# Second layer's attention: one unit of eight takes the linear term of the leaky ReLU from an fp32 product on TensorE, and four of eight go through ScalarE

## The chip, the cores and the metric

The kernel runs on one core of one Trainium2 chip. The metric is the device time of one execution in microseconds; the runs shown give 1908.71 us as the median of three (1907.74 to 1912.02). The core has a matrix engine (TensorE, PE in the profile, with its weight loads as PEld), a vector engine (VectorE, DVE), a scalar engine (ScalarE, ACT), GpSimd (POOL) and SyncE (SP), whose queue issues the DMAs here. They run side by side and meet at semaphores. SBUF is the on-chip memory of 128 partitions, PSUM the accumulator memory that TensorE writes.

## The reference, cut to what matters

Four graph layers follow one another. The change touches the third of them in order, called layer 2 (`L2`) in the code: a graph attention with 8 heads over 2048 nodes.

```python
h = (x @ W.T).reshape(n, H, D)                     # H = 8 heads, D = 16
a_src = jnp.einsum('nhd,hd->nh', h, attn_src)
a_dst = jnp.einsum('nhd,hd->nh', h, attn_dst)
attn = a_src[:, None, :] + a_dst[None, :, :]
attn = attn + adj_matrix[:, :, None] * edge_W[:, 0] + edge_b
mask = (adj_matrix > 0)[:, :, None]
attn = jnp.where(mask, attn, -jnp.inf)
attn = jnp.where(attn >= 0, attn, ALPHA * attn)    # leaky ReLU, ALPHA = 0.2
attn = jax.nn.softmax(attn, axis=1)
h_out = jnp.einsum('ijh,jhd->ihd', attn, h)
```

Per head that is a 2048 x 2048 matrix of logits, a leaky ReLU, an exponential and a product with the values.

## The kernel before, in words

`layer2_attend` holds the logits with the source j on the 128 partitions and the target i along the row. A **unit** is one block of 128 sources, one half (1024) of the targets and one head; a head has 16 blocks x 2 halves = 32 units (`UNITS`), the layer 256 (`NU`). Unit g of the text is the one with index g; two units, an even and an odd one, make a block G, here called a **pair**. Each unit passes through these steps:

- `logits(g)` on VectorE writes X, a ring of XR = 4 tiles of 128x1024 fp32. It reads the adjacency in SBUF (`adjT`) and `ND`, a row of the head copied to all partitions.
- `leaky(g)` writes the leaky ReLU into one of PR = 3 PSUM tiles (`ps`). A ScalarE unit does it there with a Prelu (line 1511). A VectorE unit does it in two halves: its logits (line 1545) are max(a + cj, nd), and line 1554 adds the linear term, a times a factor of the head, and writes the sum to PSUM.
- `shift(g)` on TensorE adds in place, with four bf16 products of 512 columns, the row maxima (line 1463) and the mask (line 1466, from `BT`, a ring of two tiles that SP's queue fills, 512 KB each).
- `exps(g)` on ScalarE writes E, a ring of ER = 3 tiles: line 1522 for a ScalarE unit, line 1520, with a bias and a scale per partition, for a VectorE unit.
- `weigh(G)` on TensorE takes both units of a pair at once: four fp32 products of 32 columns' weights, side by side in the array (line 1477), into `acc`.

The program orders are written out by hand, and each engine works through its own in order. ScalarE: `leaky(g+2)`, then `exps(g)`. TensorE: `shift(g+1)`, and behind it, for odd g, `weigh` of the pair that ends with g; so the shift of an odd unit g+1 stands behind the weigh of the pair before it. VectorE: `logits(g)`, then `leaky(g-1)`. `leaky(g)` waits for `exps(g-3)`, since it writes the same PSUM tile. SP loads a mask once both shifts of the pair two before are done.

Which unit goes where is the table `LEAKY_ON_VECTOR`: of eight units in a row (here an **octet**; 32 of them) those at places 2, 5 and 7 are VectorE's. At a head's fifth unit VectorE copies the head's sums out of `acc` (`copy_sums`, line 1561), and the first weigh of the next head waits for that.

Of the kernel before, what the change touches and what calls it, by code (L numbers as in the profile page):

```python
# [18 lines left out]
ALU = mybir.AluOpType  # L19
# [4 lines left out]
ds = bass.ds  # L24

P = 128
# [3 lines left out]
CH = 512  # L30
# [8 lines left out]
H2 = 8  # L39
# [1070 lines left out]
HALF = N // 2  # L1110
BCR = 2 * DS
WEAK = 1e-20
UNITS = 2 * NB
# [281 lines left out]
def layer2_attend(k, of_heads, V, ad, rows, nd_rows, hout, pick, cj, bj):  # L1395


    with ExitStack() as ctx:
        LEAKY_ON_VECTOR = (0, 0, 1, 0, 0, 1, 0, 1)
        PR, XR, ER, BR = 3, 4, 3, 2  # L1400
        NU = H2 * UNITS
        ND0 = k.sb(ctx, "l2_ND", [P, N])
        ND = (ND0[:, :], k.x[:, :, :].rearrange("p b f -> p (b f)"))
# [2 lines left out]
        BT = k.sb(ctx, "l2_BT", [P, BR, N], BF16)  # L1406
        sums = k.sb(ctx, "l2_sums", [P, CH])
        rden = k.sb(ctx, "l2_rden", [P, NB])
        names = ("zeroed", "logits", "leaky_act", "leaky_vec", "shifted", "exp", "weighed", "acc_copied", "turned_back", "rden", "head_out")
        s_z, s_x, s_la, s_lv, s_add, s_e, s_pv, s_ac, s_tb, s_rd, s_ho = (k.sem("l2a_" + n) for n in names)  # L1410
        s_as = [k.sem("l2a_nd_rows%d" % n) for n in range(2)]
        s_bt = [k.sem("l2a_mask%d" % n) for n in range(BR)]
        on_vector = [g % len(LEAKY_ON_VECTOR) in [n for n, on in enumerate(LEAKY_ON_VECTOR) if on] for g in range(NU)]
        vec_before = [sum(on_vector[:g]) for g in range(NU + 1)]

        def of(g):
# [10 lines left out]
        with k.block() as block, ExitStack() as pctx:  # L1427
            ps = k.ps(pctx, "l2_ps", [P, PR, 2, CH])
# [3 lines left out]
            @block.sync  # L1432
            def _(sp):
                for h in range(2):
                    sp.dma_start(ND[h], nd_rows[h].partition_broadcast(P)).then_inc(s_as[h], 16)
                for G in range(H2 * NB):
                    h, jb = divmod(G, NB)
                    if jb == 8 and 1 <= h < H2 - 1:
                        sp.wait_ge(s_x, UNITS * h)
                        sp.wait_ge(s_as[(h + 1) % 2], 16 * ((h + 1) // 2))  # L1440
                        sp.dma_start(ND[(h + 1) % 2], nd_rows[h + 1].partition_broadcast(P)).then_inc(s_as[(h + 1) % 2], 16)
                    if G >= BR:
                        sp.wait_ge(s_add, 2 * (G - BR + 1))
                        sp.wait_ge(s_bt[G % BR], 16 * (G // BR))
                    sp.dma_start(BT[:, G % BR, :], k.masks[jb]).then_inc(s_bt[G % BR], 16)

            @block.tensor
            def _(pe):
                for n in range(PR):
                    for q in range(2):  # L1450
                        mm = pe.matmul(ps[:, n, q, :], k.zeros[:, 0:P], k.zeros[:, :], start=True, stop=False, skip_group_check=True)
                mm.then_inc(s_z, 1)
                pe.matmul(acc[:, :], k.zeros[:, 0:P], k.zeros[:, :], start=True, stop=False, skip_group_check=True).then_inc(s_z, 1)

                def shift(g):
                    h, jb, half = of(g)
                    G = g // 2
                    wait_leaky(pe, g)
                    if half == 0:
                        pe.wait_ge(s_bt[G % BR], 16 * (G // BR + 1))  # L1460
                    for q in range(2):
                        i = ds(half * HALF + q * CH, CH)
                        pe.matmul(ps[:, g % PR, q, :], (pick if on_vector[g] else k.ident_b)[:, ds(h, 1)].broadcast_to([P, P]), rows[:, i], start=False, stop=False, skip_group_check=True)  # L1463
                    for q in range(2):
                        i = ds(half * HALF + q * CH, CH)
                        mm = pe.matmul(ps[:, g % PR, q, :], k.ident_b[:, :], BT[:, G % BR, i], start=False, stop=False, skip_group_check=True)  # L1466
                    mm.then_inc(s_add, 1)

                def weigh(G):
                    h, jb = divmod(G, NB)  # L1470
                    pe.wait_ge(s_e, 2 * G + 2)
                    if G == 0:
                        pe.wait_ge(s_z, 2)
                    if jb == 0 and h:
                        pe.wait_ge(s_ac, h)
                    for c in range(4):
                        mm = pe.matmul(acc[ds(c * 32, 32), :], V[:, ds((jb * H2 + h) * VW, 32)], E[:, (2 * G + c // 2) % ER, ds(c % 2 * CH, CH)],  # L1477
                                       start=jb == 0, stop=jb == NB - 1, skip_group_check=True, tile_position=(0, c * 32))
                    mm.then_inc(s_pv, 1)

                def turn_back(h):
                    pe.wait_ge(s_ac, h + 1)
                    if h:
                        pe.wait_ge(s_ho, h)
                    for b in range(4):
                        mm = pe.transpose(back[:, b, :], sums[:, ds(b * P, P)], k.ident[:, :])
                    mm.then_inc(s_tb, 1)

                shift(0)
                for g in range(NU):  # L1490
                    if g + 1 < NU:
                        shift(g + 1)
                    if g % 2:
                        weigh(g // 2)
                    if g % UNITS == 8 and g > UNITS:
                        turn_back(g // UNITS - 1)
                turn_back(H2 - 1)

            @block.scalar
            def _(act):  # L1500
                act.preload_act_table(ACT.Exp)
                act.wait_ge(s_z, 1)

                def leaky(g):
                    h, jb, half = of(g)
                    if on_vector[g]:
                        return
                    act.wait_ge(s_x, g + 1)
                    if g >= PR:
                        act.wait_ge(s_e, g - PR + 1)  # L1510
                    act.activation(ps[:, g % PR, :, :].rearrange("p q c -> p (q c)"), X[:, g % XR, :], ACT.Prelu, bias=ad[:, jb, h:h + 1], scale=of_heads["edge"][:, h:h + 1], alpha=0.2).then_inc(s_la, 1)  # L1511

                def exps(g):
                    act.wait_ge(s_add, g + 1)
                    if g >= ER:
                        act.wait_ge(s_pv, (g - ER) // 2 + 1)
                    h, jb, half = of(g)
                    src = ps[:, g % PR, :, :].rearrange("p q c -> p (q c)")
                    if on_vector[g]:
                        act.activation(E[:, g % ER, :], src, ACT.Exp, bias=bj[:, jb, h:h + 1], scale=of_heads["scale"][:, h:h + 1]).then_inc(s_e, 1)  # L1520
                    else:
                        act.activation(E[:, g % ER, :], src, ACT.Exp).then_inc(s_e, 1)  # L1522

                leaky(0)
                leaky(1)
                for g in range(NU):
                    if g + 2 < NU:
                        leaky(g + 2)
                    exps(g)

            @block.vector
            def _(v):
                v.wait_ge(s_z, 1)

                def logits(g):
                    h, jb, half = of(g)
                    if g % UNITS == 0:
                        v.wait_ge(s_as[h % 2], 16 * (h // 2 + 1))
                    if g == 2 * (NB - 2):
                        v.wait_ge(k.s_again, 16)  # L1540
                    if g >= XR:
                        wait_leaky(v, g - XR)
                    a, nd = k.adj_rows(jb, half * HALF, HALF), ND[h % 2][:, ds(half * HALF, HALF)]
                    if on_vector[g]:
                        v.scalar_tensor_tensor(X[:, g % XR, :], a, cj[:, jb, h:h + 1], nd, ALU.add, ALU.max).then_inc(s_x, 1)
                    else:
                        v.tensor_tensor(X[:, g % XR, :], a, nd, ALU.subtract).then_inc(s_x, 1)  # L1547

                def leaky(g):
                    h, jb, half = of(g)  # L1550
                    v.wait_ge(s_x, g + 1)
                    if g >= PR:
                        v.wait_ge(s_e, g - PR + 1)
                    v.scalar_tensor_tensor(ps[:, g % PR, :, :].rearrange("p q c -> p (q c)"), k.adj_rows(jb, half * HALF, HALF), of_heads["linear"][:, h:h + 1],  # L1554
                                           X[:, g % XR, :], ALU.mult, ALU.add).then_inc(s_lv, 1)

# [25 lines left out]
                if on_vector[NU - 1]:  # L1582
                    leaky(NU - 1)
# [980 lines left out]
```

## Time and profile before

| what | value |
|---|---|
| median of 3 runs | 1908.71 us |
| the profiled execution's own time | 1913.94 us |
| its span | 1912.1 us |
| mean granted TensorE clock | 0.94 of full |
| attention of layer 2 | 784 to 1263 us of the span |

The span is what the profiler saw of the execution; the rest of its own time, 1.8 us, lies around it. A timeline row gives the start, the duration, engine, line, operation, output<-inputs, and in brackets how long the engine was idle before it and what released it. The profile shows an fp32 product as two records of 512 columns. Durations of neighbours on one engine overlap a little, so the distance from start to start is what an instruction costs in a row.

### The profile page before, as it was taken

Reading aid. Unit: us, or ns where it says so; the run is one execution under the profiler, and the core shown is the slowest. Engines: PE = TensorE matmul, PEld = TensorE weight load, DVE = VectorE, ACT = ScalarE, POOL = GpSimd, SP = SyncE. Lnnn points to the kernel's source line nnn. Section 1 sums busy time; section 2 is a strip of 40 time slices with the busy share of each in tenths; the row PEclk is TensorE's granted clock in tenths of the full one; section 3 lists DMA queues with packets and bytes.
Section 4 is the critical chain, followed back from the end, with each engine's and each line's share of the span. In section 5 each row is a group of like instructions: output and inputs, shape, how many; then the busy total and the mean of one; then the engine's idle time right before and its main releaser. Section 6 shows DMA issues by size and latency. Waiting matters only on the chain. (4 is left out here: it accounts for less than half of the span.)

```text
span 1912.1 us, 19907 instructions
## 1 busy us (share of the span) xinstructions
PE 1514.6 (79%) x6700; PEld 619.0 (32%) x6700; DVE 1433.3 (75%) x1659; ACT 1228.5 (64%) x1424; POOL 214.7 (11%) x112
## 2 busy tenths in 40 slices
PE   5998868776678886588888788857977679999985
PEld 3664323332232223222222222224532233434332
DVE  4335379989749999788989988966756758787863
ACT  6666656664459995599999999952128724444432
POOL 0000048867200000000000000010002000000000
PEclk9999989999989998799999999986989979999998
DMA  7205422222222220344444444423446335555531
GB/s 276 102 1 200 182 61 70 65 67 69 66 89 88 88 88 23 132 143 166 161 164 160 144 165 165 143 72 114 175 164 200 99 110 176 159 171 166 174 101 44
DMA packets 83036, 239.24 MB, mean 125 GB/s; under 512 B 10531, under 2 KB 14766, under 8 KB 79086
## 3 DMA queue, kind: packets, MB, share of 16 engines
q1 hardware_dynamic: 82934, 237.96, 37.0%
q8 instruction: 54, 0.88, 0.2%
q14 instruction: 48, 0.39, 0.1%
HBM read 201.03 MB, written 36.90 MB: 124 GB/s over the span
## 5 line engine op out<-in xcount | busy, mean ns | idle before, releaser
L1511 ACT ACTIVATE l_ps<-l_X,l_ad,l_per_head 128x1024 f32<-128x1024 f32 x160 | 193.6, 1210 | 20.1 <-DVE l_X L1547 4.8
L2283 PE MATMUL l_acc<-l_W,l_hW 128*128 128x512 f32 x384 | 187.7, 612 | 12.5 <-DVE l_W L2423 6.1
L2372 ACT ACTIVATE l_U<-l_ps,l_e 128x1024 f32<-128x1024 f32 x96 | 106.9, 1114 | 138.7 <-PE l_ps L2272 138.7
L1477 PE MATMUL l_acc<-l_E,l_V 128*32 128x512 f32 x1024 | 136.4, 604 | 63.5 <-ACT l_E L1520 44.2
L1304 ACT ACTIVATE l_t<-l_masked,l_ad 128x1024 bf16<-128x1024 f32 x180 | 181.1, 1258 | 0.0
L977 DVE TENSOR_TENSOR_SCAN l_hs<-l_dA,l_state,l_dBu 128x512 f32<-128x512 f32 x128 | 157.1, 1270 | 19.5 <-ACT l_dA L899 9.8
L1522 ACT ACTIVATE l_E<-l_ps 128x1024 f32<-128x1024 f32 x160 | 161.3, 1008 | 9.4 <-PE l_ps L1466 9.4
L2423 DVE TENSOR_TENSOR l_W<-l_U,adjT 128x1024 f32<-128x1024 f32 x96 | 117.5, 1224 | 62.3 <-ACT l_U L2372 61.9
L1554 DVE SCALAR_TENSOR_TENSOR l_ps<-adjT,l_per_head,l_X 128x1024 f32<-128x1024 f32 x96 | 124.1, 1292 | 48.5 <-ACT l_E L1520 43.1
L714 POOL TENSOR_TENSOR l_dBu<-adjT,l_bc 128x1024 f32<-128x1024 f32 x64 | 150.4, 2356 | 66.0 <-DVE l_hs L977 51.2
L1466 PE MATMUL l_ps<-l_BT,ident_b 128*128 128x512 bf16 x512 | 152.9, 380 | 0.0
L783 PE MATMUL l_yp<-l_hs,ident 128*128 128x512 f32 x256 | 127.2, 621 | 3.2 <-DVE l_hs L984 3.2
L2415 DVE SCALAR_TENSOR_TENSOR l_ps<-l_mk,l_de,l_M 128x1024 f32<-128x1024 bf16 x96 | 123.6, 1288 | 6.1 <-ACT l_M L2358 4.4
L899 ACT ACTIVATE l_dA<-adjT,l_negA 128x512 f32<-128x512 f32 x128 | 86.0, 685 | 60.3 <-DVE l_hs L977 59.8
L1463 PE MATMUL l_ps<-l_rows,ident_b 128*128 128x512 bf16 x320 | 96.5, 383 | 30.4 <-DMA l_BT<-adj_masks 28.8
L1520 ACT ACTIVATE l_E<-l_ps,l_bj,l_per_head 128x1024 f32<-128x1024 f32 x96 | 114.3, 1191 | 1.6 <-PE l_ps L1466 1.6
L1329 DVE TENSOR_TENSOR l_R<-l_R,l_t 128x2048 bf16<-128x2048 bf16 x90 | 105.9, 1219 | 9.2 <-ACT l_t L1304 9.2
L1547 DVE TENSOR_TENSOR l_X<-adjT,l_ND 128x1024 f32<-128x1024 f32 x80 | 97.5, 1220 | 5.1 <-DMA l_ND<-l_nd_rows 5.1
L2283 PEld LDWEIGHTS l_acc<-l_W,l_hW 128*128 128x128 f32 x384 | 68.7, 191 | 89.4 <-issue 54.9
L1547 DVE TENSOR_TENSOR l_X<-adjT,x_nat 128x1024 f32<-128x1024 f32 x80 | 97.5, 1219 | 0.0
L319 DVE TENSOR_TENSOR l_P<-l_T,adjT 128x2048 f32<-128x2048 f32 x16 | 36.7, 2293 | 76.4 <-ACT l_T L369 76.4
L1662 POOL TENSOR_TENSOR l_z<-l_z,w_L_ln_g 128x512 f32<-128x512 f32 x4 | 5.2, 1299 | 785.5 <-ACT l_z L1633 785.5
(370 smaller groups left out, 2680.5 us busy)
## 6 DMA issues: line engine op xcount, KB each, us to landing
l_BT<-adj_masks SPq DMA_DIRECT2D x128, 512.0 KB, 3.3
l_mk<-l_masks SPq DMA_DIRECT2D x96, 512.0 KB, 3.6
adjT<-in_adjT SPq DMA_DIRECT2D x16, 1024.0 KB, 6.9
l_bc<-l_b_rows SPq DMA_DIRECT2D x64, 256.0 KB, 3.1
l_masks<-l_mk SPq DMA_DIRECT2D x32, 512.0 KB, 3.7
adj_bf<-l_adj_b SPq DMA_DIRECT2D x32, 256.0 KB, 2.0
adj_masks<-l_mask SPq DMA_DIRECT2D x16, 512.0 KB, 2.9
l_BT<-l_masks SPq DMA_DIRECT2D x16, 512.0 KB, 4.0
```

The source lines that it names most:

```text
L714: pool.tensor_tensor(dBu[:, g % 2, :, :], du[:, q % 2], row(bc[:, g % BR, :], CB), ALU.mult).then_inc(s_dBu, 1)
L783: mm = pe.matmul(yp[:, cb, :], k.ident[:, :], hs[:, g % HR, cb, :], start=False, stop=False, skip_group_check=True)
L977: v.tensor_tensor_scan(hs[:, g % HR, cb, :], dA[:, (CB * g + cb) % AR, :], dBu[:, g % 2, cb, :], state[:, g % DS, cb:cb + 1], ALU.mult, AL ...
L1304: act.activation(out, masked[:, h % 2, half, :, :].rearrange("p q c -> p (q c)"), ACT.Identity, bias=ad[:, jb, h:h + 1]).then_inc(s_t, 1)
L1466: mm = pe.matmul(ps[:, g % PR, q, :], k.ident_b[:, :], BT[:, G % BR, i], start=False, stop=False, skip_group_check=True)
L1477: mm = pe.matmul(acc[ds(c * 32, 32), :], V[:, ds((jb * H2 + h) * VW, 32)], E[:, (2 * G + c // 2) % ER, ds(c % 2 * CH, CH)], start=jb == 0, ...
L1511: act.activation(ps[:, g % PR, :, :].rearrange("p q c -> p (q c)"), X[:, g % XR, :], ACT.Prelu, bias=ad[:, jb, h:h + 1], scale=of_heads["e ...
L1522: act.activation(E[:, g % ER, :], src, ACT.Exp).then_inc(s_e, 1)
L1547: v.tensor_tensor(X[:, g % XR, :], a, nd, ALU.subtract).then_inc(s_x, 1)
L1554: v.scalar_tensor_tensor(ps[:, g % PR, :, :].rearrange("p q c -> p (q c)"), k.adj_rows(jb, half * HALF, HALF), of_heads["linear"][:, h:h + 1],
L2283: mm = pe.matmul(acc[:, q, :], hW[:, jb, :], W[:, g % 2, ds(q * CH, CH)], start=jb == 0, stop=jb == NB - 1, skip_group_check=True)
L2415: v.scalar_tensor_tensor(ps[:, g % 2, :, :].rearrange("p q c -> p (q c)"), mk[:, g % MR, 0, :], de[:, jb, h:h + 1], M[:, ds(half * HALF, H ...
```

## The change

The table now names three kinds. Places 0, 2, 4 and 6 of an octet are ScalarE's; 1, 3 and 7 are VectorE's; place 5 is of the new kind. There VectorE leaves out its logits and writes max(a + cj, nd) straight to PSUM (line 1566 after the change), and TensorE adds the linear term inside the shift: two fp32 products of 512 columns of `adjT` with `line[:, h, :]`, the identity scaled by the head's factor. `line` is made once by one VectorE instruction at the start of the block. The X ring has 3 tiles instead of 4. The exponential of the new kind is the one with bias and scale. The waits are counted anew, and SP's load of `ND` waits for one semaphore more.

```diff
-        LEAKY_ON_VECTOR = (0, 0, 1, 0, 0, 1, 0, 1)
-        PR, XR, ER, BR = 3, 4, 3, 2
+        ON_SCALAR, ON_VECTOR, ON_TENSOR = range(3)
+        KINDS = (ON_SCALAR, ON_VECTOR, ON_SCALAR, ON_VECTOR, ON_SCALAR, ON_TENSOR, ON_SCALAR, ON_VECTOR)
+        PR, XR, ER, BR = 3, 3, 3, 2
...
-        on_vector = [g % len(LEAKY_ON_VECTOR) in [n for n, on in enumerate(LEAKY_ON_VECTOR) if on] for g in range(NU)]
+        line = k.sb(ctx, "l2_line", [P, H2, P])
+        kind = [KINDS[g % len(KINDS)] for g in range(NU)]
+        on_vector = [n != ON_SCALAR for n in kind]
+        x_before = [sum(n != ON_TENSOR for n in kind[:g]) for g in range(NU + 1)]
...
-                        sp.wait_ge(s_x, UNITS * h)
+                        sp.wait_ge(s_x, x_before[UNITS * h])
+                        sp.wait_ge(s_lv, vec_before[UNITS * h])
...
+                    if kind[g] == ON_TENSOR:
+                        pe.wait_ge(s_li, 1)
+                        for q in range(2):
+                            pe.matmul(ps[:, g % PR, q, :], line[:, h, :], k.adj_rows(jb, half * HALF + q * CH, CH), start=False, stop=False, skip_group_check=True)
...
-                    act.wait_ge(s_x, g + 1)
+                    act.wait_ge(s_x, x_before[g + 1])
...
+                v.tensor_tensor(line[:, :, :], k.ident[:, :].unsqueeze(1).broadcast_to([P, H2, P]), of_heads["linear"].unsqueeze(2).broadcast_to([P, H2, P]), ALU.mult).then_inc(s_li, 1)
...
+                    if kind[g] == ON_TENSOR:
+                        return
...
-                    v.wait_ge(s_x, g + 1)
                     if g >= PR:
                         v.wait_ge(s_e, g - PR + 1)
+                    if kind[g] == ON_TENSOR:
+                        v.scalar_tensor_tensor(ps[:, g % PR, :, :].rearrange("p q c -> p (q c)"), k.adj_rows(jb, half * HALF, HALF), cj[:, jb, h:h + 1],
+                                               ND[h % 2][:, ds(half * HALF, HALF)], ALU.add, ALU.max).then_inc(s_lv, 1)
+                        return
+                    v.wait_ge(s_x, x_before[g + 1])
```

On TensorE, from the weigh of units 2 and 3 to the weigh of units 4 and 5 of the first octet; `l_pick` marks the shift of a unit that is not ScalarE's. Before:

```order
L1477 MATMUL l_acc<-l_E,l_V 32x512 x4
L1463 MATMUL l_ps<-l_rows,l_pick 128x512 x2
L1466 MATMUL l_ps<-l_BT,ident_b 128x512 x2
L1463 MATMUL l_ps<-l_rows,ident_b 128x512 x2
L1466 MATMUL l_ps<-l_BT,ident_b 128x512 x2
L1477 MATMUL l_acc<-l_E,l_V 32x512 x4
```

The same place after the change:

```order
L1486 MATMUL l_acc<-l_E,l_V 32x512 x4
L1468 MATMUL l_ps<-l_rows,l_pick 128x512 x2
L1472 MATMUL l_ps<-adjT,l_line 128x512 x2
L1475 MATMUL l_ps<-l_BT,ident_b 128x512 x2
L1468 MATMUL l_ps<-l_rows,ident_b 128x512 x2
L1475 MATMUL l_ps<-l_BT,ident_b 128x512 x2
L1486 MATMUL l_acc<-l_E,l_V 32x512 x4
```

The two fp32 products stand inside the shift of unit 5, behind the weigh of units 2 and 3; nothing else has moved here.

On ScalarE, from the exponential of unit 0 on, before (line 1511 is the Prelu, 1522 and 1520 are the exponentials of a ScalarE and of a VectorE unit):

```order
L1522 ACTIVATE l_E<-l_ps 128x1024
L1511 ACTIVATE l_ps<-l_X,l_ad,l_per_head 128x1024
L1522 ACTIVATE l_E<-l_ps 128x1024
L1511 ACTIVATE l_ps<-l_X,l_ad,l_per_head 128x1024
L1520 ACTIVATE l_E<-l_ps,l_bj,l_per_head 128x1024
L1522 ACTIVATE l_E<-l_ps 128x1024
L1511 ACTIVATE l_ps<-l_X,l_ad,l_per_head 128x1024
L1522 ACTIVATE l_E<-l_ps 128x1024
L1520 ACTIVATE l_E<-l_ps,l_bj,l_per_head 128x1024
L1511 ACTIVATE l_ps<-l_X,l_ad,l_per_head 128x1024
L1522 ACTIVATE l_E<-l_ps 128x1024
L1511 ACTIVATE l_ps<-l_X,l_ad,l_per_head 128x1024
```

After the change, from the same exponential (1520, 1531 and 1529 are the same three operations):

```order
L1531 ACTIVATE l_E<-l_ps 128x1024
L1529 ACTIVATE l_E<-l_ps,l_bj,l_per_head 128x1024
L1520 ACTIVATE l_ps<-l_X,l_ad,l_per_head 128x1024
L1531 ACTIVATE l_E<-l_ps 128x1024
L1529 ACTIVATE l_E<-l_ps,l_bj,l_per_head 128x1024
```

Before, an octet has 13 instructions in an irregular order; after, it has 12, four times Prelu, exponential, exponential with bias.

On VectorE, around unit 5 (1547 and 1545 are the logits of a ScalarE and of a VectorE unit, 1554 the linear term), before:

```order
L1545 SCALAR_TENSOR_TENSOR l_X<-adjT,l_cj,l_ND 128x1024
L1547 TENSOR_TENSOR l_X<-adjT,l_ND 128x1024
L1554 SCALAR_TENSOR_TENSOR l_ps<-adjT,l_per_head,l_X 128x1024
L1545 SCALAR_TENSOR_TENSOR l_X<-adjT,l_cj,l_ND 128x1024
L1547 TENSOR_TENSOR l_X<-adjT,l_ND 128x1024
```

and after, from the linear term of unit 3 on:

```order
L1570 SCALAR_TENSOR_TENSOR l_ps<-adjT,l_per_head,l_X 128x1024
L1559 TENSOR_TENSOR l_X<-adjT,l_ND 128x1024
L1566 SCALAR_TENSOR_TENSOR l_ps<-adjT,l_cj,l_ND 128x1024
L1557 SCALAR_TENSOR_TENSOR l_X<-adjT,l_cj,l_ND 128x1024
L1559 TENSOR_TENSOR l_X<-adjT,l_ND 128x1024
```

Unit 5 has one VectorE instruction instead of two. An octet has 11 VectorE instructions before and after: units 1, 3 and 7 have two each, the five others one.

## Rows read from the trace of the kernel before

**Rows 1.** Busy time in the attention (start:end, length; busy us and instructions per engine)

```profile
784.00:1263.00 479.00, 387.18 (x2076) 107.63 (x2076) 425.74 (x374) 451.16 (x416) 0.00 (x0) 0.99 0.46 154
```

**Rows 2.** Waits of ScalarE there (total us, times, longest)

```profile
ACT l_E L1522 <- PE l_ps L1466: 9.4, 10, 2.0
```

**Rows 3.** Timeline from unit 2's exponential to unit 8's Prelu (start, duration)

```profile
1000.97 1.19 ACT L1520 ACTIVATE l_E<-l_ps,l_bj,l_per_head 128x1024 f32<-128x1024 f32 x1
...
1002.06 1.02 ACT L1522 ACTIVATE l_E<-l_ps 128x1024 f32<-128x1024 f32 x1
...
1003.13 1.07 PE L1477 MATMUL l_acc<-l_E,l_V 128*32 128x512 f32 x8
1003.17 1.21 ACT L1511 ACTIVATE l_ps<-l_X,l_ad,l_per_head 128x1024 f32<-128x1024 f32 x1
1003.81 1.28 DVE L1545 SCALAR_TENSOR_TENSOR l_X<-adjT,l_cj,x_nat 128x1024 f32<-128x1024 f32 x1
1004.13 0.60 PE L1463 MATMUL l_ps<-l_rows,l_pick 128*128 128x512 bf16 x2
1004.32 1.01 ACT L1522 ACTIVATE l_E<-l_ps 128x1024 f32<-128x1024 f32 x1
1004.57 0.59 PE L1466 MATMUL l_ps<-l_BT,ident_b 128*128 128x512 bf16 x2
1005.01 1.22 DVE L1547 TENSOR_TENSOR l_X<-adjT,x_nat 128x1024 f32<-128x1024 f32 x1
1005.23 1.19 ACT L1520 ACTIVATE l_E<-l_ps,l_bj,l_per_head 128x1024 f32<-128x1024 f32 x1
...
1006.15 1.28 DVE L1554 SCALAR_TENSOR_TENSOR l_ps<-adjT,l_per_head,l_X 128x1024 f32<-128x1024 f32 x1
...
1006.51 1.21 ACT L1511 ACTIVATE l_ps<-l_X,l_ad,l_per_head 128x1024 f32<-128x1024 f32 x1
```

**Rows 4.** Timeline, exponentials of unit 0 of three octets in a row

```profile
1011.00 1.01 ACT L1522 ACTIVATE l_E<-l_ps 128x1024 f32<-128x1024 f32 x1
...
1025.52 1.01 ACT L1522 ACTIVATE l_E<-l_ps 128x1024 f32<-128x1024 f32 x1
...
1041.10 1.01 ACT L1522 ACTIVATE l_E<-l_ps 128x1024 f32<-128x1024 f32 x1
```

**Rows 5.** Timeline, last unit of the last head

```profile
1259.78 0.59 PE L1466 MATMUL l_ps<-l_BT,ident_b 128*128 128x512 bf16 x2
1260.41 1.21 ACT L1520 ACTIVATE l_E<-l_ps,l_bj,l_per_head 128x1024 f32<-128x1024 f32 x1 [1.14 <-PE l_ps L1466]
```

**Rows 6.** Timeline, two fp32 products between bf16 ones in layer 3

```profile
1700.63 1.88 PE L2283 MATMUL l_acc<-l_W,l_hW 128*128 128x512 f32 x4
...
1702.34 0.59 PE L2272 MATMUL l_ps<-l_mk,ident_b 128*128 128x512 bf16 x2
```

**Rows 7.** Timeline, start of the second head

```profile
850.86 0.68 DVE L1561 COPY l_sums<-l_acc 128x512 f32<-128x512 f32 x1
...
851.69 1.06 PE L1477 MATMUL l_acc<-l_E,l_V 128*32 128x512 f32 x8 [1.51 <-DVE l_sums L1561]
...
853.76 1.02 ACT L1522 ACTIVATE l_E<-l_ps 128x1024 f32<-128x1024 f32 x1 [0.95 <-PE l_ps L1466]
```

**Rows 8.** The mask loads of line 1445: all, and two of them by timeline

```profile
  PE l_ps L1463: 29.2, 60
...
DMA to landing us min/median/max: 3.2/3.3/8.4
...
864.93 0.32 SPq L1445 DMA_DIRECT2D l_BT<-adj_masks  x1
...
868.49 0.59 PE L1463 MATMUL l_ps<-l_rows,ident_b 128*128 128x512 bf16 x2 [0.32 <-DMA l_BT<-adj_masks]
...
949.36 0.32 SPq L1445 DMA_DIRECT2D l_BT<-adj_masks  x1
...
954.40 0.59 PE L1463 MATMUL l_ps<-l_rows,l_pick 128*128 128x512 bf16 x2 [0.39 <-DMA l_BT<-adj_masks]
```

More of the change, by code:

```diff
@@ L1408, in layer2_attend @@
         rden = k.sb(ctx, "l2_rden", [P, NB])
-        names = ("zeroed", "logits", "leaky_act", "leaky_vec", "shifted", "exp", "weighed", "acc_copied", "turned_back", "rden", "head_out")
-        s_z, s_x, s_la, s_lv, s_add, s_e, s_pv, s_ac, s_tb, s_rd, s_ho = (k.sem("l2a_" + n) for n in names)
+        names = ("line", "zeroed", "logits", "leaky_act", "leaky_vec", "shifted", "exp", "weighed", "acc_copied", "turned_back", "rden", "head_out")
+        s_li, s_z, s_x, s_la, s_lv, s_add, s_e, s_pv, s_ac, s_tb, s_rd, s_ho = (k.sem("l2a_" + n) for n in names)
         s_as = [k.sem("l2a_nd_rows%d" % n) for n in range(2)]
         s_bt = [k.sem("l2a_mask%d" % n) for n in range(BR)]
-        on_vector = [g % len(LEAKY_ON_VECTOR) in [n for n, on in enumerate(LEAKY_ON_VECTOR) if on] for g in range(NU)]
+        line = k.sb(ctx, "l2_line", [P, H2, P])
+        kind = [KINDS[g % len(KINDS)] for g in range(NU)]
+        on_vector = [n != ON_SCALAR for n in kind]
+        x_before = [sum(n != ON_TENSOR for n in kind[:g]) for g in range(NU + 1)]
         vec_before = [sum(on_vector[:g]) for g in range(NU + 1)]
```

## The prediction

> **What bounds the kernel now.** The change stays inside one stage, so I read first the busy times of that stage: in 479 us ScalarE is busy for 451, VectorE for 426, TensorE for 387 [rows 1]. ScalarE looks full, and its waits say the same: it waited for TensorE only 10 times, 9.4 us in all, in front of line 1522 [rows 2]. The timeline shows how it is full. From start to start [rows 3] an exponential before a Prelu takes 1003.17 - 1002.06 = 1.11 us, a Prelu 1004.32 - 1003.17 = 1.15, an exponential before another 1005.23 - 1004.32 = 0.91, one with bias before a plain one 1002.06 - 1000.97 = 1.09, and one with bias before a Prelu 1006.51 - 1005.23 = 1.28. The old octet has 5 Prelus, 4 exponentials before a Prelu, 1 before another, 2 with bias before a plain one and 1 with bias before a Prelu: 5.75 + 4.44 + 0.91 + 2.18 + 1.28 = 14.56 us. Measured it is 1025.52 - 1011.00 = 14.52 [rows 4]. So ScalarE alone sets the octet.
>
> A second thing is to be seen in the same rows, and it decides the forecast. The exponential of unit 5 at 1005.23 has two conditions that come true almost together. One is ScalarE's own order. The other is a chain through TensorE: the exponential of unit 3 ends at 1002.06 + 1.02 = 1003.08, the weigh of units 2 and 3 starts 0.05 later, the shift of unit 5, which stands behind it, starts 1.00 later at 1004.13, and its last product ends at 1004.57 + 0.59 = 1005.16 [rows 3]. That is 0.07 before the exponential starts. Where ScalarE really waits for a shift, it starts 0.04 after the end: 1260.41 against 1259.78 + 0.59 = 1260.37 [rows 5]. TensorE has plenty of idle time in the sum, and none in this chain.
>
> **The change part by part.** *ScalarE.* It loses one Prelu in an octet, and one exponential becomes one with bias. The new order is four times Prelu, exponential, exponential with bias: 1.15 + 0.91 + 1.28 = 3.34 us a pair, 13.36 an octet, 1.16 less than now. If ScalarE remained the bound, 32 octets would give back 37.1 us.
>
> *The chain through TensorE.* In the new table each odd unit goes as unit 5 does now. Per pair: 0.05 to the weigh, 1.00 to the shift, 1.03 for the shift (1005.16 - 1004.13), 0.04 to the exponential, 1.19 for the exponential with bias [rows 3, 5], together 3.31. In three pairs of four this just fits under ScalarE's 3.34. In the fourth the shift of unit 5 carries two fp32 products. The nearest rows are those of layer 3, with the same 128x128 weights and 512 columns: four records start at 1700.63 and the bf16 product behind them at 1702.34, 1.71 us on, with the weight loads hidden [rows 6]. Two bf16 products would be 1004.57 - 1004.13 = 0.44, so the bounds for the insertion are 0.44 below (which fp32 rows exclude) and 1.88, the whole length of the four records, above; I take 1.71. The weigh stands ahead of this shift in TensorE's order and waits for unit 3's exponential, so nothing of the 1.71 can be done early, although VectorE has unit 5's part ready long before. Behind the exponential of unit 5 ScalarE's Prelu of unit 8 and all that follows are queued. This pair takes 3.31 + 1.71 = 5.02.
>
> New octet: 3 x 3.34 + 5.02 = 15.04 us, against 14.52: +0.52, times 32 = +16.6 us. With 1.88 in place of 1.71 it is +22; with ScalarE's gain intact and a product of 0.44 (pair 3.75) it would be 13.77 an octet, -24, the lower bound.
>
> The Trainium skill, page "TensorE: Matmul & The Clock Gate", section "Back-to-back issue gap", gives about 131 ns per product of 512 columns in a sustained stream of loads and products. By that the four records would take 0.52 and the octet 13.85, some 21 us faster in all; the rows, at 0.43 a record, speak against it, and nothing in the sum uses it.
>
> *VectorE.* Start to start its instructions take 1005.01 - 1003.81 = 1.20 (two operands and a scalar) and 1006.15 - 1005.01 = 1.14 (two operands) [rows 3]; for the linear term I take 1.20 too. Old octet 5 x 1.14 + 6 x 1.20 = 12.90, new 4 x 1.14 + 7 x 1.20 = 12.96, well below 15.04. An ordinary pair asks 1.14 + 2 x 1.20 = 3.54, 0.2 more than ScalarE's 3.34, but the pair of unit 5 asks only 2.34 of 5.02, so VectorE goes into the next three ahead. The third X tile less is covered by the same slack. The new instruction for unit 5 has the form of line 1554, which also writes PSUM. The one that builds `line` runs while the stage waits for its first loads. I put nothing for these.
>
> *Head starts.* There the octet is now 1041.10 - 1025.52 = 15.58, 1.06 more [rows 4]: the copy takes 0.68 and the weigh stands idle for it, and ScalarE then idles 0.95 [rows 7]. After the change the copy stands behind unit 3's linear term, which may start when unit 0's exponential is done: 1.20 for it, 0.68 for the copy, and about 0.15 of hand-overs make the weigh start 2.0 after that exponential where it else starts 1.1 after, so 0.9, up to 1.1 if VectorE is 0.2 behind. Seven times: -1 to +0.3 us, put at 0.
>
> *Masks.* A mask is asked for when an odd shift ends and lands 3.3 us later in the median; the even shift that wants it starts 3.56 after the request (864.93 to 868.49) [rows 8]. In the new ordinary pair that shift can start up to 0.04 + 3.34 + 1.19 + 0.05 - 0.88 = 3.74 after the odd one's end before it holds up the weigh (0.88 for its four products, twice 0.44). So about 0.15 us of room. Of the 60 waits [rows 8] 12, the very first load apart, lie above 3.7 (for one 954.40 - 949.36 = 5.04), by 8.5 us together. Three of four pairs are tight, so 6 us, of which some 2 to 3 are paid today: +3, between 0 and +15 if the usual 3.56 also grows by 0.15 as the loads come closer together.
>
> Sum: 16.6 + 3 = +20 us (rounded), on the profiled execution's 1913.94 = 1934. The median of the runs lies 5.2 below that execution, and the change should act on both alike: 1908.71 + 19.6 = 1928.
>
> **The rivals.** *ScalarE remains the bound*: the product hides in TensorE's idle time (92 of 479 us, rows 1, against 32 x 1.71 = 55). Then -37, some 1872. For it speaks the sum of busy times, against it the order of the chain: that idle time lies in front of the weigh, where unit 5's shift can't go. 3%.
>
> *Cost and gain cancel*: only about 1.16 of the 1.71 is seen per octet, because unit 5's shift or its exponential has half a microsecond that I don't see. The change then does nothing, 1909. Against it the 0.07 us of room in rows 3. 5%; another 4% for anything between this and the first.
>
> *Masks become the bound of the ordinary pairs*: if each of the 96 is 0.2 us late, 19 us more come on top, 1947. For it: 0.15 us of room and waits up to 8.4 us in the tail [rows 8]; against: the pair of unit 5 leaves its mask 1.7 us more, and the load there has time to catch up. 9%.
>
> *The clock falls to 1.2 GHz* in the idle stretches: the stage has now 0.99 of full with 387 us of busy TensorE in 479 [rows 1], and it would get busier. 1%, beyond 1980.
>
> **How the numbers follow.** The forecast holds 78% (slower by 11 to 29 us), the rivals 3, 5, 4, 9 and 1. A measurement of this kernel tells a difference of about 0.2%, 3.8 us, from none. Faster: the first rival, the stretch between, and a part of the second, 0.07. Same: most of the second, 0.04. Slower: 0.89. The range of 1916 to 1940 leaves out the fast cases (12%) and the heavy end of the mask case.
>
> **What would show it.** Right: exponentials of unit 0 about 15.0 us apart; ScalarE idle some 1.6 us in front of each exponential of unit 5, released by TensorE's mask product, 32 times, 50 to 55 us in all; records of the new product 0.43 apart; 3.34 us from Prelu to Prelu in the other pairs; VectorE idle mostly before unit 7's or unit 1's linear term. Wrong: octets of 13.4 us without that wait, or a wait in ordinary pairs behind a mask's landing, or Prelus that wait for VectorE's logits, which would mean that VectorE or the shorter X ring binds.

## The result and the profile after

The changed kernel takes 1935.87 us in the median of four runs, against 1909.02 for the kernel before, measured beside it: a ratio of 1.0121, with a 95% interval of 1.0092 to 1.0151, or 17.6 to 28.8 us slower (23.1 in the middle; the two medians by themselves differ by 26.9). The forecast was 1928, in a range of 1916 to 1940, and +19.6 us. So the direction was right and the size 4 to 7 us too small.

In the profiled execution the attention reaches from 783 to 1290 us of the span; this is its row of busy times (columns as in [rows 1]):

```profile
783.00:1290.00 507.00, 438.31 (x2166) 132.80 (x2208) 430.35 (x376) 420.69 (x384) 0.00 (x0) 0.99 0.43 146
```

The stage is 28 us longer, ScalarE has 30 us less to do (421 against 451 in rows 1), and the time has gone up all the same. What ScalarE waits for says why (total us, times, longest):

```profile
ACT l_E L1529 <- PE l_ps L1475: 64.9, 44, 2.7
...
ACT l_E L1531 <- PE l_ps L1475: 2.3, 3, 0.9
```

Before, line 1522 waited 9.4 us in 10 waits [rows 2]. Now line 1529, the exponential with bias, waits 64.9 us for the mask product that ends a shift; 54.2 of them lie in front of the 32 exponentials of unit 5, where 50 to 55 were forecast. One octet's unit 5 in the timeline of the changed kernel, TensorE first:

```profile
1013.05 1.07 PE L1486 MATMUL l_acc<-l_E,l_V 128*32 128x512 f32 x8 [0.43 <-ACT l_E L1529]
1014.05 0.60 PE L1468 MATMUL l_ps<-l_rows,l_pick 128*128 128x512 bf16 x2
1014.49 1.88 PE L1472 MATMUL l_ps<-adjT,l_line 128*128 128x512 f32 x4
1016.21 0.59 PE L1475 MATMUL l_ps<-l_BT,ident_b 128*128 128x512 bf16 x2
```

and ScalarE over the same time:

```profile
1014.24 1.01 ACT L1531 ACTIVATE l_E<-l_ps 128x1024 f32<-128x1024 f32 x1
1016.84 1.21 ACT L1529 ACTIVATE l_E<-l_ps,l_bj,l_per_head 128x1024 f32<-128x1024 f32 x1 [1.60 <-PE l_ps L1475]
1018.14 1.21 ACT L1520 ACTIVATE l_ps<-l_X,l_ad,l_per_head 128x1024 f32<-128x1024 f32 x1
```

The product takes 1016.21 - 1014.49 = 1.72 us in the middle of the shift that stands behind the weigh of 1013.05; the shift ends at 1016.21 + 0.59 = 1016.80, and the exponential starts 0.04 later, after 1.60 us of idleness. This is the chain of [rows 3] with one link longer.

The octets, taken from the starts of unit 0's exponential over all 256 units, in the profiled executions (31 intervals; the lateness is what the intervals add up to above the two medians):

| | kernel before | changed |
|---|---|---|
| octet within a head, median | 14.53 | 15.07 |
| octet with a head start, median | 15.59 | 16.17 |
| lateness above the medians, all 31 | 2.0 | 10.0 |
| first to last exponential | 471.8 | 497.4 |

The 25.6 us between the last figures are 31 x 0.54 = 16.8, 7 x 0.04 = 0.3 for the head starts, 8.0 for the lateness, and 0.5 for the last octet, of which only the first seven units are in the figure. Of the lateness 6.8 us are masks: in the kernel before 5 pairs behind a late mask lose 1.9 us, in the changed kernel 7 pairs lose 8.7. Another 1.0 is the first octet of the stage, which takes 16.10 us instead of 15.07 (before: 14.54). It isn't a mask, since with three mask tiles (below) it still takes 15.98.

The spans differ by only 1931.8 - 1912.1 = 19.7 us, because the part from the start of the last exponential on was 5.0 us shorter and the part ahead of the first 0.9. The change leaves that code as it is. In the 14 profiled executions of this study, one of each kernel, the part behind took 645.6 to 653.3 us; the three kernels with the old table lie at 650.9 to 651.7, the others all over the range. Whether the 5.0 us are scatter or hang on the change, no run here settles. The 26.9 us between the medians and the 23.1 of the ratio lie on either side of what the stage lost.

### The profile page after: what moved, and what is told of

It is laid out like the page before. It is cut to its first block and busy times, and to the rows that moved or that the text cites. A ratio compares the mean times of both kernels' runs of the same rounds, so it can differ in the third digit from the quotient of the medians.

```text
span 1931.8 us, 20017 instructions
## 1 busy us (share of the span) xinstructions
PE 1556.6 (81%) x6745; PEld 640.3 (33%) x6828; DVE 1437.6 (74%) x1660; ACT 1197.4 (62%) x1392; POOL 214.5 (11%) x112
## 5 line engine op out<-in xcount | busy, mean ns | idle before, releaser
L1529 ACT ACTIVATE l_E<-l_ps,l_bj,l_per_head 128x1024 f32<-128x1024 f32 x128 | 153.3, 1198 | 66.5 <-PE l_ps L1475 64.9
L1520 ACT ACTIVATE l_ps<-l_X,l_ad,l_per_head 128x1024 f32<-128x1024 f32 x128 | 154.7, 1209 | 18.2 <-DVE l_X L1559 5.9
L1531 ACT ACTIVATE l_E<-l_ps 128x1024 f32<-128x1024 f32 x128 | 128.6, 1005 | 2.4 <-PE l_ps L1475 2.3
L1291 PE MATMUL l_masked<-l_ab,l_dI 128*128 128x512 bf16 x253 | 75.7, 388 | 23.9 <-ACT l_t L1304 11.0
L1468 PE MATMUL l_ps<-l_rows,ident_b 128*128 128x512 bf16 x249 | 74.8, 379 | 24.2 <-DMA l_BT<-adj_masks 19.9
L1291 PE MATMUL l_masked<-x_nat,l_dI 128*128 128x512 bf16 x253 | 74.5, 382 | 18.9 <-ACT l_t L1304 12.3
```

The source lines that it names most:

```text
L1291: mm = pe.matmul(masked[:, h % 2, half, q, :], dI[:, h, :], ab[u][:, i], start=False, stop=h >= H2 - 2, skip_group_check=True)
```

## The experiments

Each kernel was timed beside the kernel before, and times are compared through the ratio to it. Octets are read from the profiled execution as above.

**The product left out.**

```diff
                     if kind[g] == ON_TENSOR:
                         pe.wait_ge(s_li, 1)
-                        for q in range(2):
-                            pe.matmul(ps[:, g % PR, q, :], line[:, h, :], ...
```

> The changed kernel with the two fp32 products of each octet's unit 5 left out (so the linear term is missing there); all waits and everything else stay. Theory (the product lies whole in the chain weigh - shift - exponential): every pair 3.34 us, octets 13.36 us apart instead of 15.06, 32 x 1.71 = 55 us less than the changed kernel, some 1881 to 1885, and ScalarE no longer idle before unit 5's exponential; a bit less is won if mask loads come late more often in the shorter octets. Rival (the new order of the units or VectorE sets the octet): time near 1936, octets stay above 14.5.

Measured: 1893.7 us, ratio 0.9886 (0.987 to 0.9903). That is 0.0235 below the changed kernel, some 45 us, where 55 were expected; the stage is 45.8 us shorter. The timeline shows clean pairs at the expected length, from one exponential with bias to the next, and just ahead of them a pair whose mask came late:

```profile
949.72 0.38 PE L1468 MATMUL l_ps<-l_rows,ident_b 128*128 128x512 bf16 x1 [2.46 <-DMA l_BT<-adj_masks]
...
952.54 1.20 ACT L1527 ACTIVATE l_E<-l_ps,l_bj,l_per_head 128x1024 f32<-128x1024 f32 x1 [0.94 <-PE l_ps L1473]
...
955.89 1.20 ACT L1527 ACTIVATE l_E<-l_ps,l_bj,l_per_head 128x1024 f32<-128x1024 f32 x1
...
959.23 1.19 ACT L1527 ACTIVATE l_E<-l_ps,l_bj,l_per_head 128x1024 f32<-128x1024 f32 x1
...
962.57 1.20 ACT L1527 ACTIVATE l_E<-l_ps,l_bj,l_per_head 128x1024 f32<-128x1024 f32 x1
...
967.18 1.21 ACT L1527 ACTIVATE l_E<-l_ps,l_bj,l_per_head 128x1024 f32<-128x1024 f32 x1 [1.18 <-PE l_ps L1473]
```

3.35, 3.34 and 3.34 us; the exponential at 952.54 came 1.86 us late, behind the mask for which TensorE waited 2.46. The last interval, 1.27 too long, is not a mask but a head start: its weigh waited 1.36 us for VectorE's copy of the sums. The shortest octets are 13.36, but the median of those within a head is 14.02. TensorE's waits for masks in this kernel:

```profile
PE l_ps L1468 <- DMA l_BT<-adj_masks: 30.5, 35, 5.4
```

So the product is the cause of the loss, whole: its removal shortens unit 5's pair from 5.04 to 3.34 us in the median and leaves a kernel that is faster than the one before. And the pairs that are left are all so tight that the loads of the masks take a part of the gain back: 22 pairs behind a late mask lose 16.0 us, against 7 pairs and 8.7 us in the changed kernel. With 1.4 us more at the head starts that accounts for the difference between 55 and 45.8.

**The product twice.**

```diff
                         for q in range(2):
                             pe.matmul(ps[:, g % PR, q, :], line[:, h, :], ...
+                            pe.matmul(ps[:, g % PR, q, :], line[:, h, :], ...
```

> The changed kernel with each of the two fp32 products issued twice (the linear term is added twice). Theory: another 1.71 us per octet in the same chain, octets 16.77 apart, +55 us, some 1990. Rival (part of the product is hidden by other waits): a slope below 50 us.

Measured: 1991.72 us, ratio 1.0404 (1.0379 to 1.0429), 0.0283 above the changed kernel or 54 us. Octets are 16.79 against 15.07: +1.72 each, the whole of the product again. None of it hides anywhere. The stage grew by 54.8 us, against 55 expected.

**Three mask tiles, and its control.**

```diff
-        PR, XR, ER, BR = 3, 3, 3, 2
+        PR, XR, ER, BR = 3, 2, 3, 3
```

> The changed kernel with three mask tiles instead of two (BR = 3), for which the X ring is cut from 3 tiles to 2. Theory (late masks cost about 8 us more than they did before the change): octets without a head start all at 15.06 us, ring waits for masks gone, 8 to 11 us less than the changed kernel, some 1926. Rival (the late octets come from something else, such as VectorE or the head start): no change, 1936. If two X tiles are too few, ScalarE's Prelus wait for VectorE and the time rises.

> The changed kernel with two X tiles instead of three, nothing else: the control for the run with three masks. Theory: VectorE has 2 us of slack per octet and the Prelus don't wait, so the time is that of the changed kernel, 1936 within 3. Rival (the X ring matters, and 4 to 3 did too): slower by 5 us or more.

The control has `BR = 2` and only the shorter X ring. Measured: three masks 1931.31 us, ratio 1.0094 (1.0077 to 1.0111); the control 1943.02, ratio 1.0156 (1.0141 to 1.0172). The third mask tile is thus worth 0.0062, some 12 us, where the two rings are otherwise alike. The waits of TensorE for masks, with three tiles:

```profile
  PE l_ps L1468: 5.5, 1
```

One wait is left, the very first load. The lateness of the octets falls to 2.3 us, against 14.1 in the control and 10.0 in the changed kernel. So the late octets are the masks, but for the first one. The control missed its expectation: with two X tiles it took some 7 us more than with three (1.0156 against 1.0121, with intervals that overlap). Its octets within a head are still 15.07, its head starts 16.49 instead of 16.17 (7 x 0.32 = 2.2 us), and the rest is more lateness, of which the X ring need not be the cause: two octets of 18.50 and 18.35 us make 6.7 of the 14.1. There TensorE had waited 2.15 and 2.05 us for a mask, and from 841.8 to 845.2 and from 1268.5 to 1271.9 us its granted clock was 0.50 (1.2 GHz). Against the changed kernel as it stands the version with three masks gained 5 us, where 8 to 11 were expected.

This is what a late mask looks like in the changed kernel, request, shift and exponentials:

```profile
1003.32 0.32 SPq L1450 DMA_DIRECT2D l_BT<-adj_masks  x1
...
1008.76 0.59 PE L1468 MATMUL l_ps<-l_rows,ident_b 128*128 128x512 bf16 x2 [2.13 <-DMA l_BT<-adj_masks]
...
1009.72 1.07 PE L1486 MATMUL l_acc<-l_E,l_V 128*32 128x512 f32 x8
1009.82 1.02 ACT L1531 ACTIVATE l_E<-l_ps 128x1024 f32<-128x1024 f32 x1 [0.64 <-PE l_ps L1475]
...
1011.79 1.21 ACT L1529 ACTIVATE l_E<-l_ps,l_bj,l_per_head 128x1024 f32<-128x1024 f32 x1 [0.94 <-PE l_ps L1475]
```

5.44 us from the request to the shift; the median of the shifts that waited is 3.5, in this trace and in the one before. The weigh stands behind the late shift, the next shift behind the weigh, and ScalarE waits twice, 0.64 and 0.94.

**The kernel before with the shorter X ring.**

```diff
-        PR, XR, ER, BR = 3, 4, 3, 2
+        PR, XR, ER, BR = 3, 3, 3, 2
```

> The kernel before with the X ring cut from 4 tiles to 3, as the change does, and nothing else. Theory: no effect, octets stay at 14.52 us and the time within 3 us of before. Rival (the shorter ring is part of the extra loss, as two tiles instead of three cost 0.32 us per head start in the changed kernel): 2 us or more slower, seen at the head starts.

Measured: 1913.9 us, ratio 1.0007 (0.9988 to 1.0025): the same. Octets 14.51, head starts 15.57. In the kernel before, the fourth X tile was free to give.

**Unit 5 to VectorE, no product.**

```diff
-        KINDS = (ON_SCALAR, ON_VECTOR, ON_SCALAR, ON_VECTOR, ON_SCALAR, ON_TENSOR, ON_SCALAR, ON_VECTOR)
+        KINDS = (ON_SCALAR, ON_VECTOR, ON_SCALAR, ON_VECTOR, ON_SCALAR, ON_VECTOR, ON_SCALAR, ON_VECTOR)
```

> The changed kernel with unit 5 given to VectorE like units 1, 3 and 7: no fp32 product, four units on ScalarE, four on VectorE. Theory: the chain through TensorE fits under 3.34 us a pair, ScalarE needs 13.36 per octet, VectorE 4 x 1.14 + 8 x 1.20 = 14.16 and some 1.4 more per head, so VectorE binds: octets near 14.2, head starts near 15.5, and with late masks some 8 to 14 us less than the kernel before. Rival (the chain or the masks cost as much as the table wins): octets at 14.5 or more, no gain.

Measured: 1913.75 us, ratio 1.0009 (0.9992 to 1.0025): no gain, but not for either of the two reasons. The octets within a head are as expected, 14.1 in the median. The head starts are 17.9, where 15.5 was expected, and that eats it all. One of them, VectorE's copy and TensorE and ScalarE around it, and then the row of busy times behind the copy (columns as in [rows 1]; the granted clock is the third figure from the end):

```profile
1029.71 0.68 DVE L1577 COPY l_sums<-l_acc 128x512 f32<-128x512 f32 x1
...
1030.54 1.94 PE L1486 MATMUL l_acc<-l_E,l_V 128*32 128x512 f32 x8 [3.39 <-DVE l_sums L1577]
...
1034.33 1.20 ACT L1529 ACTIVATE l_E<-l_ps,l_bj,l_per_head 128x1024 f32<-128x1024 f32 x1 [4.68 <-PE l_ps L1475]
```

```profile
1029.70:1036.50 6.80, 5.96 (x20) 1.47 (x24) 5.35 (x6) 2.07 (x2) 0.00 (x0) 0.50 0.17 48
```

Now that VectorE is the bound it is behind, and the copy, far back in its order, holds up the first weigh by 3.4 us and ScalarE by 4.7. A part of it comes from TensorE's clock: after the idle stretch the granted clock is 0.50, which is 1.2 GHz, and from the weigh to the exponential it takes 1034.33 - 1030.54 = 3.79 us, where [rows 7] has 853.76 - 851.69 = 2.07 at the full clock. The same fall is seen at all seven head starts (TensorE idle 2.8 to 3.5 us before it, 2.6 to 3.8 us from weigh to exponential); together it costs 8.9 us.

**The shift of unit 5 ahead of the weigh, with two and with three mask tiles.**

```diff
-        PR, XR, ER, BR = 3, 3, 3, 2
+        PR, XR, ER, BR = 3, 2, 4, 2
...
-                    if g + 1 < NU:
+                    if g + 1 < NU and kind[g + 1] != ON_TENSOR:
                         shift(g + 1)
+                    if g + 2 < NU and kind[g + 2] == ON_TENSOR:
+                        shift(g + 2)
                     if g % 2:
                         weigh(g // 2)
```

> The changed kernel with the shift of unit 5 moved ahead of the weigh of units 2 and 3, for which the E ring gets a fourth tile and the X ring gives one up. Theory (the product costs because it stands behind that weigh): the shift can start when VectorE's part of unit 5 is ready, about 1.45 us after unit 2's exponential, and ends 2.74 later, so unit 5's exponential starts 4.2 after unit 2's ends instead of 4.95: octets at 14.35, some 20 us less than the changed kernel, level with the kernel before. Rival (the weigh, now late, holds up the next shift, or the product costs wherever it stands): octets stay at 15.06.

> The same with three mask tiles too, and the scaled identities made head by head in a ring of two to make room. Theory: octets at 14.35 without late ones, some 8 us less than with two masks, 1905 to 1908 where the kernel before has 1910: a little faster than it. Rival: as for the two-mask run, or VectorE's eight small instructions at the head starts cost what the third mask wins.

Measured: 1926.9 us, ratio 1.0088 (1.0064 to 1.0111), and with three masks 1920.36, ratio 1.0037 (1.0022 to 1.0052). Both stay above the kernel before. The first rival holds: octets are 15.09 in both, where 14.35 was expected. The pair of unit 5 does shrink, from 5.04 to 4.47, but the pair of unit 7 grows from 3.35 to 3.93. The timeline of the three-mask version around the moved shift:

```profile
1007.06 1.88 PE L1472 MATMUL l_ps<-adjT,l_line 128*128 128x512 f32 x4
...
1009.30 1.07 PE L1486 MATMUL l_acc<-l_E,l_V 128*32 128x512 f32 x8
1009.41 1.20 ACT L1531 ACTIVATE l_E<-l_ps,l_bj,l_per_head 128x1024 f32<-128x1024 f32 x1 [1.03 <-PE l_ps L1475]
...
1011.27 1.06 PE L1486 MATMUL l_acc<-l_E,l_V 128*32 128x512 f32 x8
...
1013.34 1.20 ACT L1531 ACTIVATE l_E<-l_ps,l_bj,l_per_head 128x1024 f32<-128x1024 f32 x1 [0.48 <-PE l_ps L1475]
```

The weigh that was passed starts at 1009.30; the next, which could have started when the exponential of 1009.41 ended (1010.61), starts only at 1011.27, behind the late weigh and the shift of unit 6, and unit 7's exponential waits 0.48 behind it. The delay was shared between two pairs, not taken away. The gain that there is comes from elsewhere: head starts of 15.16 instead of 16.17, and fewer late masks (lateness 4.7, and 0.8 with three). With two mask tiles the weighs still wait as long for the copy, 8.8 us in all against 8.9; whether it is the order or the fourth E tile that keeps this from ScalarE, no run separates.

**The copy of the sums earlier**, in the kernel before, in the changed kernel and with four units on VectorE (the last with two and with three mask tiles; with three, the unused scaled identities are left out and `XR` is 3).

```diff
-                    if g >= UNITS and g % UNITS == 5:
+                    if g >= UNITS and g % UNITS == 3:
                         copy_sums(g // UNITS - 1)
```

> The kernel before with the copy of a head's sums moved in VectorE's order from unit 5 of the next head to unit 3, nothing else. Theory (the 1.06 us of a head start is the first weigh that waits for this copy): head starts at 14.5 us instead of 15.58, 7 x 1.06 = 7 us less, ratio near 0.996. Rival (the last weigh of the old head is not done by then, and VectorE waits for it): no gain or a loss.

> The changed kernel with the copy of the sums moved from unit 5 to unit 3 in the same way. Theory: head starts at 15.1 instead of 16.17 us, some 8 us less than the changed kernel, ratio to before near 1.008. Octets of 15.06 stay. Rival as for the kernel before with it.

> Four units on ScalarE and four on VectorE, with the copy of the sums at unit 3. Theory (the head starts of 17.9 us in the run with four VectorE units are the copy, which stands far back in the order of an engine that is now behind): head starts fall to about 15.2 (14.1 plus VectorE's own 1.1 to 1.4 for copy and division), 7 x 2.7 = 19 us less than that run, ratio to before near 0.991, the first version below both. Rival (VectorE's work per head costs this wherever it stands): head starts stay above 17.

> The same with three mask tiles (the scaled identities, unused here, make room). Theory: VectorE sets the octet at 14.1 to 14.2, masks were late only in a few octets there, so 0 to 6 us less than with two masks, ratio to before 0.988 to 0.992. Rival: with VectorE as the bound late masks are absorbed, and the third tile gives nothing.

| | time | ratio (95%) | octet | with head start |
|---|---|---|---|---|
| before, copy at 3 | 1907.41 | 0.997 (0.9952 to 0.9988) | 14.52 | 14.51 |
| changed, copy at 3 | 1930.95 | 1.0084 (1.006 to 1.0109) | 15.07 | 15.09 |
| four on VectorE, copy at 3 | 1894.56 | 0.9907 (0.9877 to 0.9937) | 14.54 | 14.40 |
| the same, three masks | 1897.33 | 0.9911 (0.9883 to 0.994) | 14.11 | 14.71 |

In all four the head start costs nothing, or little (0.6 us in the last), any more. The first two came out as expected by the ratio, 0.997 for 0.996 and 1.0084 for 1.008, though the stage of the kernel before got only 3.3 us shorter: 7.5 went at the head starts, and the lateness rose from 2.0 to 6.5. In the third the ratio is the expected one, the octets are longer than expected (14.54 for 14.1) and the head starts shorter (14.40 for 15.2). No stretch of its attention behind the first octet has a granted clock below the full one. The version with four units on VectorE and the early copy is faster than both kernels, by about 18 us against the kernel before (12 to 24 by the interval). Some 6 of them the same move of the copy gives in the kernel before too; 12 are left for the table. Its waits show the new bound: ScalarE hardly waits for shifts, and what TensorE's weight loads wait for is VectorE:

```profile
PEld l_ps L1468 <- DVE l_ps L1570: 118.6, 120, 1.7
...
ACT l_E L1529 <- PE l_ps L1475: 11.6, 18, 1.2
```

The third mask tile made no difference there, as its rival said: the medians are 14.11 in place of 14.54 within a head, but over the whole stage, from the first exponential to the last, it is 456.6 against 457.4. That VectorE catches up between late masks would explain it, but is not shown.

## Why the prediction was right, point by point

**What bounds.** Right: ScalarE set the old octet, 0.07 us ahead of the chain weigh - shift - exponential. (Beside the 10 waits in front of line 1522 there were two, of 1.6 us, in front of line 1520.) The whole forecast hung on these 0.07 us in [rows 3], and they are borne out by the two runs with the product left out and doubled: -1.7 us for unit 5's pair and +1.72 us per octet, its full length both ways.

**ScalarE's gain.** Right: 3.34 us in the three other pairs in the median (3.34, 3.34, 3.35), and 13.36 for clean octets without the product.

**The product.** Right: 1.72 against 1.71, taken from four records of layer 3. The octet was 15.04 on paper and is 15.07. Term: 16.6 against 32 x 0.54 = 17.3 measured.

**VectorE, the X ring, the building of `line`.** Right in size: the Prelus wait for VectorE only 5.9 us, nearly all of it (4.8) the start of the stage, and the kernel before with three X tiles is unchanged. "The third X tile less is covered by the same slack" doesn't extend to one tile further: with two the head starts are 0.32 us longer.

**Head starts.** Predicted between -1 and +0.3, measured +0.3.

**Masks.** This term was mis-sized: +3 predicted, 6.8 measured. The mechanism was the one named, a tail of slow landings in front of pairs with little room. The share was right too: the prediction let three quarters of what lies above 3.7 us reach ScalarE, and in the changed kernel it is 8.7 of 11.6 us, over 10 waits. What failed is the amount, which was read from a single trace: 8.5 us in 12 waits. The kernel before with three X tiles, whose octets are the same, has 18 such waits with 13.5 us, so one trace tells this sum only to several microseconds. What was "paid today" is 1.9, not 2 to 3. It is not that the new order makes loads slow: 15 loads of the kernel before and 13 of the changed one landed later than 3.7 us, the first apart. The 0.15 us of room was small as well, since it stands on one row of 3.56; the median of the 59 waits behind the first is 3.48. What no run shows is by how much the term changes from one execution to the next: each trace gives one value. The third mask tile, against its control with two X tiles, is worth 12 us.

**The start of the stage.** Put at nothing in the prediction, measured +1.0. Both kernels begin at the half clock: from 786.0 to 789.5 us the granted clock is 0.50 before and 0.56 after. In the changed kernel the first exponential with bias waits 0.62 us there for its shift, and unit 8's Prelu starts 0.37 late.

**The sum.** Forecast 19.6, stage 25.6: 5.0 of the 6.0 between them are lateness (8.0 for 3), 0.7 the octets and 0.3 the head starts. The rest up to the 26.9 between the medians is within their interval. The range held the result with 4 us to spare.

**The rivals.** ScalarE as the bound, and cost and gain cancelling, both fell with the doubled product. Masks as the bound of all ordinary pairs did not come: 7 pairs were late, not 96. The clock stayed at 0.99 of full in the stage, so this rival did not come either; in other kernels of this study, behind longer waits of TensorE for the copy or for a mask, the granted clock did fall to 0.50.

What stays open: which of the mask loads are slow, and why (the trace shows landings from 3.2 to 8.4 us before and from 3.0 to 8.4 after, without a pattern that I could test).

## What to carry to other kernels

Idle time of an engine is only usable where it lies: TensorE had 92 us of it in this stage, and 0.07 in the chain through which unit 5 passes, so an instruction put there costs its full length. Before work is moved, write down the loop of waits that each step closes (here 3.31 us beside ScalarE's 3.34) and see how much room the second-longest loop has, for transfers too. And when an engine becomes the bound, look where in its order it serves the others: one copy moved two places forward turned a version without gain into one that is 0.9% faster than the kernel before. Where TensorE is made to wait for such a copy, look at its granted clock behind the wait too: the wait was 3.4 us, and ScalarE lost 4.7.

## What was not expected of the hardware

How short a wait can be followed by the half clock. In the control with two X tiles TensorE waited 2.15 us for a mask in front of a product at 841.74 us, and from 841.8 to 845.2 us its granted clock was 0.50; in the changed kernel it waited 2.13 us in front of the product at 1008.76, and the clock stayed full. What tells the two apart, these runs don't show.

The spread of code that the change leaves alone: the part of the span behind the stage took 645.6 to 653.3 us in 14 profiled executions of 14 kernels, so a difference of two profiles can be off by several microseconds where the sum over the stage is not.
